# Transposes of the attention context one head earlier in a fused decoder block with routed experts

## The edit

The four transposes of unit g - 1's context are issued after step 5, behind the value matmuls of that step, and no longer after step 6. VectorE's reciprocal and division move up by one row maximum likewise. The waits that stand ahead of the transposes (for ScalarE's copies out of the bank that they write) move with them. The transposes of the normalised context stay where they are, after step 8.

```diff
@@ VectorE @@
                 ahead = g * H + LEAD
                 maxima(ahead, ahead + 5)
                 whole_maxima(max_round(g + 1, 0))
-                maxima(ahead + 5, ahead + 7)
+                maxima(ahead + 5, ahead + 6)
                 normalise_context(g - 1)
-                maxima(ahead + 7, ahead + 12)
+                maxima(ahead + 6, ahead + 12)
                 attention_output(g - 1)
@@ TensorE @@
                 if 2 <= g < UNITS + 2:
                     cross_queries(g - 2)
-                steps(g, 5, 7)
+                steps(g, 5, 6)
                 if 2 <= g < UNITS + 2:
 
                     pe.wait_ge(*xq.hi.done(g - 2))
...
                     pe.wait_ge(*x3T_sb.done(g - 2 - UNITS))
                 context_T(g - 1)
-                steps(g, 7, 9)
+                steps(g, 6, 9)
                 normalised_context_T(g - 1)
```

## The program it belongs to

```python
def attention(q, k, v, bias, visible):        # per head
    w = softmax(q @ k.T / sqrt(8) + bias, masked by visible)
    return w @ v

def reference(x):
    r = layernorm(x)
    r = r + proj(attention(*split(ln1(r) @ c_attn_w), causal))
    r = r + x_proj(attention(lnx(r) @ q_attn_w, *split(enc @ x_kv_w), scorer_logits, tril + 2))
    r = r + gelu(ln2(r) @ fc_w) @ mlp_proj_w
    x = x + layernorm(r)
    z = layernorm(x)
    y = swiglu(z @ sw1) @ sw2 + sum(top-2 gate * (swiglu(z @ rw1[e]) @ rw2[e]) for e in 8 experts)
    return x + layernorm(y)
```

## Baseline

| | |
|---|---|
| time, median of 3 runs | 227.86 us (220.01 to 229.21) |
| the profiled execution's own time | 220.11 us |
| its span on the slowest core | 218.1 us (all cores 214.8 to 218.1) |
| TensorE matmul busy | 183.9 us, 84% |
| VectorE busy | 160.3 us, 74% |
| ScalarE busy | 120.8 us, 55% |
| GpSimd busy | 86.7 us, 40% |
| chain that ended last | TensorE 50%, VectorE 25%, GpSimd 8% |
| row maxima (L1147) | 128 of 557 ns mean, 67.4 us busy |

### One profiled run, no edit

How to read it: one execution, slowest core, us unless ns; L and a number is a source line. 1 busy time by engine, 2 the same in 40 slices (tenths; PEclk the granted TensorE clock), 3 DMA queues, 4 the chain that set the end, 5 groups by cost and what they waited for, 6 DMA issues and landing times.

```text
span 218.1 us, 5566 instructions; the slowest of 8 cores (214.8 to 218.1 us)
## 1 busy us (share of the span) xinstructions
PE 183.9 (84%) x2078; PEld 120.6 (55%) x2078; DVE 160.3 (74%) x510; ACT 120.8 (55%) x199; POOL 86.7 (40%) x189
## 2 busy tenths in 40 slices
PE   5548842977999999998999888998999999999970
PEld 5326522544666656555666554765555866566760
DVE  5798592576796876978769760386892899899893
ACT  2234851356667776675766679756669123725311
POOL 5699789336143345433354223034220123004003
PEclk9995965599999999999999999999999999999995
DMA  3746418544200202012020000000000000000101
GB/s 93 164 117 185 108 48 175 145 119 135 95 9 21 69 6 66 20 32 57 9 72 13 12 6 9 0 5 0 0 3 0 0 0 2 3 0 2 48 2 48
DMA packets 12723, 10.34 MB, mean 47 GB/s; under 512 B 1886, under 2 KB 11992, under 8 KB 12696
## 3 DMA queue, kind: packets, MB, share of 16 engines
q1 hardware_dynamic: 12408, 9.20, 16.2%
q0 software_dynamic: 288, 0.79, 1.3%
HBM read 3.71 MB, written 0.52 MB: 19 GB/s over the span
## 4 chain that ended last, share of the span: by engine, by line
PE 50%; DVE 25%; POOL 8%; SPq 6%; issue 5%; DMA 2%; ACT 2%; DVEq 0%; POOLq 0%; ACTq 0%
PE ps L1511 14%; DVE rowmax L1147 8%; PE ps L1704 7%; PE ps L1641 6%; PE ps L1836 6%; SPq L500 4%; PE ps L1785 3%; PE ps L1502 3%; PE ps L1652 3%; SPq L558 2%; POOL xq_op L628 2%; DMA xq_op<-q_parts 2%; POOL tiny L642 2%; PE ps L1647 1%; DVE h L1184 1%
## 5 line engine op out<-in xcount | busy, mean ns | idle before, releaser
L1147 DVE TENSOR_REDUCE rowmax<-ps 128x3 f32<-128x384 f32 (+1 forms) x128 | 67.4, 557 | 26.8 <-PE ps L1600 25.7
L858 ACT ACTIVATE probs<-ps 128x768 f32<-128x768 f32 (+1 forms) x64 | 51.9, 813 | 32.8 <-PE ps L1652 32.3
L1600 PE MATMUL ps<-identb,masks 64*128 64x128 bf16 x256 | 33.8, 223 | 0.0
L1652 PE MATMUL ps<-identb,masks 64*128 64x128 bf16 x256 | 33.4, 221 | 0.0
L946 ACT ACTIVATE silu_a<-ps,w_ffn 128x512 f32<-128x512 f32 x17 | 11.6, 683 | 21.1 <-PE ps L1511 21.1
L1836 PEld LDWEIGHTS ps<-w_ffn,hT 128*128 128x128 f32 x144 | 19.1, 191 | 7.1 <-issue 5.3
L1641 PE MATMUL ps<-q_op,k_op 64*128 64x256 bf16 x64 | 18.5, 289 | 4.9 <-DVE rowmax L1147 2.8
L1836 PE MATMUL ps<-w_ffn,hT 128*128 128x128 f32 x144 | 20.0, 279 | 0.1
L1652 PEld LDWEIGHTS ps<-identb,masks 64*128 64x128 bf16 x256 | 18.6, 97 | 1.1
L1600 PEld LDWEIGHTS ps<-identb,masks 64*128 64x128 bf16 x256 | 18.9, 98 | 0.5
L1586 PE MATMUL ps<-k_op,q_op 64*128 64x256 bf16 x64 | 16.4, 296 | 2.6 <-DVE rowmax L1147 2.2
(11 more groups left out here) (212 smaller groups left out, 439.7 us busy)
## 6 DMA issues: line engine op xcount, KB each, us to landing
w_ffn<-w_experts SPq DMA_DIRECT2D x3, 579.0 KB, 5.1
q_op<-q_parts SPq DMA_DIRECT2D x12, 128.0 KB, 2.4
xq_op<-q_parts SPq DMA_DIRECT2D x24, 64.0 KB, 2.0
k_op<-k_parts POOLq DMA_DIRECT2D x6, 128.0 KB, 3.3
k_op<-k_parts SPq DMA_DIRECT2D x6, 128.0 KB, 2.5
wmlp_all<-w_mlp SPq DMA_DIRECT2D x1, 516.0 KB, 5.4
x_all<-x SPq DMA_DIRECT2D x2, 256.0 KB, 3.4
xk_op<-silu_a SPq DMA_DIRECT2D x6, 64.5 KB
```

The costliest lines, as they stand in the source:

```text
L858: act.activation(probs[:, four % 2, 2 * (n % 2):2 * (n % 2) + 2, 0:width], ps[:, 2 * (n % 2):2 * (n % 2) + 2, 0:width], ACT.Exp).then_inc( ...
L1147: dve.tensor_reduce(rowmax[:, g % 2, :, column_of(h)], scores, AX.X, ALU.max).then_inc(s_max.sem, 1)
L1600: last = pe.matmul(blocks, mask_q[own_rows(h), s], unit_columns(h), start=False, stop=s == 1, skip_group_check=True)
L1652: last = pe.matmul(blocks, mask_k[own_rows(h), s], unit_columns(h), start=False, stop=s == 1, skip_group_check=True)
```

## Timing with the edit

Slower: a run takes 1.4% more time than it did.

| | before | after |
|---|---|---|
| median of all runs | 224.05 us (220.01 to 229.21, 4 runs) | 223.94 us (222.13 to 230.55, 4 runs) |
| ratio of undisturbed runs | | 1.0137, 95% interval 1.0095 to 1.018 |
| profiled execution, span of the slowest core | 220.11 us, 218.1 us | 223.39 us, 221.6 us |
| mean span of the eight cores | 216.7 us | 219.6 us |
| row maxima (L1147) on VectorE | 67.4 us busy | 67.6 us busy |

The change makes the kernel slower by 1.4%, about 3.0 us.

The account below looks back on a forecast made before the run. TensorE was taken to bound the attention units, except at the context, where a chain through VectorE does. Six units losing 0.5 us make 3.0, less one swallowed 2.5, on 220.1 us: 222.6 us, range 220.0 to 231.0.

Parts of the forecast that it names:

- The chain from the transposes to the next row maximum: At the context in each attention unit: still 2.11 us through reciprocal and division, now releasing step 8; 0.5 us lost per unit.
- The wait of the normalised transposes for the division: TensorE's idle 0.32 us ahead of the normalised context's transposes, six times, 1.8 us in all, was to go.
- The transfer of the cross queries: One wait of 1.0 us for the cross queries might swallow one unit's loss, leaving 2.5 of 3.0 us.
- The level of the sum: Whole kernel: 2.5 us added to the profiled execution's 220.1 us gave 222.6 us, slower by about 1.1%.
- The way to no loss: Rival case ahead of step 8: division done while TensorE is behind in steps 6 and 7; 1.8 us saved, 218.3 us.

## Review

### Why the mechanism held and the predicted number still pointed the wrong way

The main cause of the slowdown: TensorE may issue the query scores of a step only when the row maximum of two steps before has left their bank. With reciprocal and division moved ahead of the row maximum of step 6, that maximum ends late, and TensorE sits idle for 0.88 us ahead of step 8 in each of six units. Before, it waited 0.32 us ahead of the normalised transposes and about 0.10 us ahead of step 9 (0.47 us lay between the starts of these two, 0.37 after the change). The difference, 0.46 us, is the loss of a unit: from the value matmuls of step 5 to those of step 9 it takes 4.13 us instead of 3.67. Over six units that is 24.69 against 21.92 us, 2.77 us, where the whole kernel lost 3.0 (2.1 to 4.0 by the interval of the ratio, 1.0137). In the profiled executions the eight cores take 2.9 us longer on the mean: 2.6 lie between the first unit's value matmuls of step 5 and the sixth's of step 9, and 0.3 ahead of them, where nothing was changed and the granted clock differs from core to core (0.76 to 0.90). TensorE's granted clock was 1.00 in these units before and after, so the clock is no part of the 2.77 us. With the transposes of the normalised context issued ahead of step 8, so that they fill the stall, 0.50 us of the 2.77 were left.

Point by point:

- **The chain from the transposes to the next row maximum keeps its length and releases step 8 instead of step 9.** Right. From the transposes' start to step 9 the prediction had 2.99 us (2.11 to the release of step 8, 0.88 for step 8 and the normalised transposes); measured were 2.96 (2.20 and 0.76). Two small errors cancel. The stall was forecast at 0.85 us and measured at 0.88, and the loss in a unit at 0.5 and measured at 0.46.
- **The wait of the normalised transposes for the division goes.** Right: 1.8 us in six waits before, none after. It was no gain, since the wait ahead of step 8 stands earlier on the same path.
- **The transfer of the cross queries swallows one unit's loss.** The prediction let a wait of 1.0 us for this transfer absorb the loss of one unit. The term was mis-sized: 0.5 us was taken off for it. From the first unit's reciprocal to the sixth's the eight cores take 66.43 us on the mean before and 68.47 after, 2.04 more, where five units lose 2.31; so 0.27 us were swallowed. The wait before was 1.0 us on the core whose rows were read, but 0.3 on another. So the 2.5 us of the sum (3.0 less 0.5) agree with 2.77 less 0.27 by luck: two errors of 0.23 us cancel.
- **The level of the sum.** This is the step that failed. The prediction added 2.5 us to the 220.1 us of one execution, at the lowest end of the three timed runs, and gave 222.6 us as the time, "slower by about 1.1%". But the median it was to be compared with was 227.86 us (224.05 with a fourth run), so the number itself lies 2.3% below the time before, as if the kernel became faster. Measured, it became slower by 1.4%; the median is 223.94 us. As a ratio the same sum is 222.6 / 220.1 = 1.011, within the measured interval of 1.0095 to 1.018. The sum of the rows is a difference; it belongs on the same statistic of the kernel before as the time that is forecast.
- **A wait that wasn't foreseen and cost nothing.** At four units the transposes now wait 0.20 us for ScalarE's copy of the cross queries. A gap of 0.20 us stood behind the value matmuls before too, ahead of step 6. And the first and the sixth unit, which have no such wait, lose 0.46 us like the others. With only VectorE's reciprocal and division moved up, and the transposes in their old place, the six units even lost 5.07 us.
- **The way to no loss** (the stall is filled by steps 6 and 7) did not come: the two steps ended near 86.08 us, and step 8 could start only at 86.95.

Why neither half helps by itself is seen in VectorE's idle time behind the maximum of step 5. Before it was 0.58 us, and the maximum of step 6 then ran beside the four transposes. With the whole change VectorE idles 0.78 us, with either half alone 1.17. Where TensorE's transposes are moved, value matmuls and transposes follow one another without a score; where only VectorE's reciprocal and division are moved, VectorE waits for transposes while a score is ready. The latter is plain to see: step 6's scores were issued at 84.00 us, VectorE stood idle until 85.08 and reduced them only at 85.88, behind the division.

So VectorE takes its queue in order, whatever is ready further back. The Trainium skill says the same on the page "PSUM — Partial Sum Buffer", section "Engine vs sequencer instructions": "ScalarE/VectorE/GpSimdE queues are strict FIFO." The trace agrees, by the 1.17 us of idle time.

### What to carry to other kernels

Moving the start of a chain one step earlier doesn't help if the next engine's queue puts the chain ahead of the work that the first engine will wait for next: with two banks, ask for each step which reduction it waits for and what stands ahead of that in the queue. Place a burst of the second engine so that work of the first which needs nothing from it lies beside it (here 0.44 us of transposes, moved into the stall of each of six units, gave back 2.3 of 2.8 us). The second engine's own idle time is not the measure: it was 0.78 us in a unit with the 2.77 us lost and with 0.50. When a sum of rows is turned into a time, add it to the statistic that will be compared, or state it as a ratio.

### What was not expected of the hardware

Nothing in the engines' own durations: a row maximum took 557 ns before and 556 after, the division 0.42 us in both. That the local losses come through to the whole time only in part was not expected in this size: 2.84 us in the units with only the transposes moved came out as 2.0 us on cores 4 to 7, and 5.07 with only reciprocal and division moved as 4.15. A part of the difference is the cross queries' transfer. From the value matmuls of step 9 in the fourth unit to those of step 5 in the fifth, where it is waited for, the cores took 9.65 to 10.31 us before (9.97 on the mean, 10.12 on cores 4 to 7) and, with only the transposes moved, 9.64 on each: 0.33 us less, or 0.48 on cores 4 to 7. Behind the sixth unit's step 9 cores 4 to 7 take 92.5 us in both, so the rest lies ahead of the units; what it is there was not settled.
